# Counting a 16-bit copy of the gates in three of the ten steps of a median search

### Which function is being tuned?

```python
def reference(x, W1, W2):                       # x: (64, 256, 56, 56) fp32
    y = mean(group_norm(x, G=32), axis=1)       # (64, 3136)
    y = relu(y @ W1.T)                          # W1: (196, 3136)
    y = sigmoid(y @ W2.T)                       # W2: (3136, 196)
    idx = argsort(abs(y), axis=1)[:, :1568]     # the smaller half of the 3136 gates
    y[rows, idx] = 0.0
    return x + broadcast(y over the 256 channels)
```

### What was edited?

After each sigmoid ScalarE also copies the upper 16 bits of every gate, read as bf16 at a stride of two, to a dense bf16 tile. That tile takes the place of the `ranks` tile, which is used only behind the search. Steps 1, 2 and 3 of each search count this copy; step 0 and steps 4 to 9 count the fp32 gates as before. Step 1 waits for the copy.

```diff
 BITS, STEPS = 3, 10
+HIGH_STEPS = STEPS - -(-16 // BITS)          # 4
...
         ranks = sb("ranks", [P, PIECE], I16)
+        high_gates = ranks[:].bitcast(BF16)
...
+            def keep_high(pair):
+                act.wait_ge(gate_made, pair + 1)
+                sc.copy(high_gates, upper(gates[:])).then_inc(high_made, 1)
...
-                 (A, 0), (E, 0), (Z, 0), (D, 0, 0), (D, 0, 1), (R, 2, 0), ...
+                 (A, 0), (E, 0), (Z, 0), (HG, 0), (D, 0, 0), (D, 0, 1), (R, 2, 0), ...
-                 (R, 5, 0), (Z, 1), (V, 4), (D, 1, 0), ...
+                 (R, 5, 0), (Z, 1), (HG, 1), (V, 4), (D, 1, 0), ...
-                 ... (G, 1, 6), (Z, 2), (D, 2, 0), (V, 6), ...
+                 ... (G, 1, 6), (Z, 2), (HG, 2), (D, 2, 0), (V, 6), ...
-                 ... (Z, 3), (G, 2, 10), (G, 2, 11), (D, 3, 0), ...
+                 ... (Z, 3), (HG, 3), (G, 2, 10), (G, 2, 11), (D, 3, 0), ...
...
             def count(pair, k):
                 if k == 0:
                     dve.wait_ge(gate_made, pair + 1)
-                v.tensor_scalar(ties, gates[:], value[k], None, ALU.is_lt, ALU.add,
+                if k == 1:
+                    dve.wait_ge(high_made, pair + 1)
+                values = high_gates if 0 < k < HIGH_STEPS else gates[:]
+                v.tensor_scalar(ties, values, value[k], None, ALU.is_lt, ALU.add,
                                 accum_out=below).then_inc(counted, 1)
```

More of the change, by code:

```diff
@@ L209, in gate_kernel @@
         gate_made = sem("gate_made")
+        high_made = sem("high_made")
         part_made = sem("part_made")
@@ L643, in _ @@
             R, U0, U, Q, V, K = sum_rows, keep_pilot, keep_means, square, variance_of, keep_pixels
-            A, E, Z, D, G = parts, relu, sigmoid, split, copy_spread
+            A, E, Z, HG, D, G = parts, relu, sigmoid, keep_high, split, copy_spread
             run([(R, 0, 0), (R, 0, 1), (U, 0), (V, 0), (K, 0), (R, 1, 0), (R, 1, 1), (U, 1), (V, 1), (K, 1),
-                 (A, 0), (E, 0), (Z, 0), (D, 0, 0), (D, 0, 1), (R, 2, 0), (U0, 2), (Q, 2, 0, 2), (R, 2, 1),
+                 (A, 0), (E, 0), (Z, 0), (HG, 0), (D, 0, 0), (D, 0, 1), (R, 2, 0), (U0, 2), (Q, 2, 0, 2), (R, 2, 1),
                  (U, 2), (Q, 2, 2, 3), (R, 3, 0), (Q, 2, 3, 4), (U0, 3), (Q, 3, 0, 1), (V, 2), (Q, 3, 1, 2),
@@ L650, in _ @@
                  (R, 4, 1), (U0, 4), (Q, 4, 0, 1), (K, 3), (Q, 4, 1, 3), (A, 1), (U, 4), (E, 1), (Q, 4, 3, 4),
-                 (R, 5, 0), (Z, 1), (V, 4), (D, 1, 0), (U0, 5), (Q, 5, 0, 1), (R, 5, 1), (D, 1, 1), (K, 4),
+                 (R, 5, 0), (Z, 1), (HG, 1), (V, 4), (D, 1, 0), (U0, 5), (Q, 5, 0, 1), (R, 5, 1), (D, 1, 1), (K, 4),
                  (Q, 5, 1, 2), (U, 5), (Q, 5, 2, 4), (R, 6, 0), (V, 5), (U0, 6), (Q, 6, 0, 2), (K, 5),
-                 (R, 6, 1), (Q, 6, 2, 3), (A, 2), (G, 1, 2), (U, 6), (E, 2), (Q, 6, 3, 4), (G, 1, 6), (Z, 2),
+                 (R, 6, 1), (Q, 6, 2, 3), (A, 2), (G, 1, 2), (U, 6), (E, 2), (Q, 6, 3, 4), (G, 1, 6), (Z, 2), (HG, 2),
                  (D, 2, 0), (V, 6), (G, 1, 7), (D, 2, 1), (R, 7, 0), (G, 1, 10), (U0, 7), (Q, 7, 0, 2),
                  (G, 1, 15), (R, 7, 1), (K, 6), (Q, 7, 2, 3), (U, 7), (Q, 7, 3, 4), (V, 7), (K, 7), (A, 3),
-                 (G, 2, 2), (E, 3), (G, 2, 5), (G, 2, 7), (Z, 3), (G, 2, 10), (G, 2, 11), (D, 3, 0), (G, 2, 12),
+                 (G, 2, 2), (E, 3), (G, 2, 5), (G, 2, 7), (Z, 3), (HG, 3), (G, 2, 10), (G, 2, 11), (D, 3, 0), (G, 2, 12),
                  (G, 2, 13), (G, 2, 14), (G, 2, 15), (D, 3, 1), (G, 3, 2), (G, 3, 5), (G, 3, 7), (G, 3, 10),
```

### What does the profiler show before the change?

One profiled execution on the slowest core, in us unless ns is written; L12 is line 12 of the kernel. 1 busy time (PEld: TensorE's weight loads), 2 busy tenths in 40 slices (PEclk: granted clock), 3 DMA queues, 4 the chain that ended last, 5 costly groups with the idle time before them and its releaser, 6 DMA issues.

```text
span 191.4 us, 3337 instructions; the slowest of 8 cores (186.0 to 191.4 us)
## 1 busy us (share of the span) xinstructions
PE 144.4 (75%) x1271; PEld 62.9 (33%) x1271; DVE 109.4 (57%) x284; ACT 74.1 (39%) x173; POOL 59.6 (31%) x60
## 2 busy tenths in 40 slices
PE   0049999998969699999999999999999731147200
PEld 0013454642323422554624452344463110011000
DVE  0049496003657559911546685995686877889400
ACT  2001112013858466846864673697002540013200
POOL 6000010103000436002302025862203989729910
PEclk9999999999999858888679698886978965555555
DMA  5999999999999999997999999999911688089997
GB/s 135 250 303 321 334 353 312 348 301 351 328 326 328 330 321 329 397 367 177 268 327 378 196 323 273 389 356 346 350 67 72 265 338 337 0 341 377 362 349 250
DMA packets 13432, 56.80 MB, mean 297 GB/s; under 512 B 1108, under 2 KB 2644, under 8 KB 13284
## 3 DMA queue, kind: packets, MB, share of 16 engines
q1 hardware_dynamic: 13128, 56.30, 88.1%
q10 hardware_dynamic: 288, 0.29, 0.6%
HBM read 30.90 MB, written 25.69 MB: 296 GB/s over the span
## 4 chain that ended last, share of the span: by engine, by line
PE 46%; DMA 15%; SPq 14%; DVE 10%; POOL 5%; issue 3%; ACT 2%; POOLq 1%; ACTq 0%
DMA xs<-x 15%; SPq L249 11%; PE net_bank L488 9%; PE sums_ps L332 9%; PE spread_ps L474 6%; PE net_bank L408 6%; PE stat_bank L381 5%; PE net_bank L440 5%; DVE marks L774 4%; POOL xs L700 4%; DVE xs L737 2%; SPq L279 2%; PE count_bank L448 2%; DVE count_consts L784 1%; DVE count_consts L779 1%
## 5 line engine op out<-in xcount | busy, mean ns | idle before, releaser
L488 PE MATMUL net_bank<-count_consts 128*128 128x512 f16 x145 | 42.9, 424 | 12.7 <-DMA count_consts<-count_table 12.1
L700 POOL TENSOR_TENSOR xs<-xs,gate_copy 128x784 f32<-128x784 f32 x22 | 40.4, 1850 | 31.8 <-ACT gate_copy L635 31.8
L737 DVE TENSOR_TENSOR xs<-xs,spread_ps 128x784 f32<-128x784 f32 x42 | 38.5, 967 | 10.0 <-PE spread_ps L474 9.8
L574 ACT ACTIVATE marks<-xs,small 128x1568 uint8<-128x1568 f32 x24 | 38.5, 1603 | 0.5
L774 DVE TENSOR_SCALAR_CACHE_REDUCE marks<-gates,count_consts 128x392 uint8<-128x392 f32 x40 | 24.8, 621 | 21.3 <-ACT gates L616 20.0
L332 PE MATMUL sums_ps<-xs,consts 128*32 128x392 f32 x256 | 30.3, 564 | 1.4 <-DMA xs<-x 1.3
L474 PE MATMUL spread_ps<-masks,count_consts 128*128 128x392 bf16 x64 | 21.8, 414 | 6.3 <-DVE masks L810 3.1
L488 PEld LDWEIGHTS net_bank<-count_consts 128*128 128x128 f16 x145 | 13.6, 109 | 29.4 <-DMA count_consts<-count_table 12.1
L748 DVE BATCH_NORM_STATS2 masks<-xs 128x6 f32<-128x392 f32 x32 | 15.2, 552 | 12.0 <-DMA count_consts<-count_table 12.0
L635 ACT COPY gate_copy<-spread_ps 128x392 f32<-128x392 f32 x22 | 10.4, 486 | 28.2 <-PE spread_ps L474 26.0
L779 DVE SCALAR_TENSOR_TENSOR count_consts<-count_bank,count_consts 128x16 int32<-128x16 f32 x40 | 7.0, 174 | 20.6 <-PE count_bank L448 20.5
(11 more groups left out here) (62 smaller groups left out, 110.3 us busy)
## 6 DMA issues: line engine op xcount, KB each, us to landing
xs<-x SPq DMA_DIRECT2D x32, 784.0 KB, 24.3
out<-xs SPq DMA_DIRECT2D x18, 784.0 KB, 12.4
out<-xs SPq DMA_DIRECT2D x5, 1568.0 KB, 6.2
w_sb<-w SPq DMA_DIRECT2D x1, 2352.0 KB, 27.6
out<-xs SPq DMA_DIRECT2D x5, 392.0 KB, 3.4
w_sb<-w SPq DMA_DIRECT2D x2, 784.0 KB, 29.1
out<-xs SPq DMA_DIRECT2D x1, 1176.0 KB, 6.0
w_sb<-w_rest SPq DMA_DIRECT2D x2, 392.0 KB, 29.9
```

Source lines behind the costliest of these rows:

```text
L488: t.matmul(bank[:, :], before, before.unsqueeze(1).to_broadcast([P, 4, P]), start=True, stop=True)
L574: sc.activation(unread, xs[:, n % SLOTS, t2, h * CUT:(h + 1) * CUT], ACT.Square, bias=minus_shift[n % 2], accum_out=squares[n % 2][:, j:j ...
L700: nc.gpsimd.tensor_tensor(values, values, gate, ALU.add).then_inc(pool_added, 1)
L737: v.tensor_tensor(values, values, gate, ALU.add).then_inc(added, 1)
```

### What were the times without the change?

| what | before |
|---|---|
| median of 3 runs | 191.25 us |
| profiled execution, span of the slowest core (core 4) | 191.4 us |
| spans of the 8 cores | 186.0 to 191.4 us |
| TensorE matmul busy | 144.4 us (75%) |
| VectorE busy | 109.4 us (57%) |
| ScalarE busy | 74.1 us (39%) |
| GpSimd busy | 59.6 us (31%) |
| chain that ended last, by engine | PE 46%, DMA 15%, SyncE's queue 14%, DVE 10%, POOL 5%, ACT 2% |
| 40 counts of the search (line 774) | 24.8 us busy on VectorE, 4% of the chain |

### What was expected?

The prediction took TensorE to bound three of the four searches and a chain of VectorE counts and small matmuls the last. Its terms gave 191.25 + 0.5 - 0 = 191.7 us, range 190.9 to 192.3 us.

### Faster or slower?

Slower: a run takes 1.2% more time than it did.

| what | before | after |
|---|---|---|
| median of 21 runs each, one series | 191.14 us (190.18 to 192.91) | 192.94 us (191.64 to 194.23) |
| ratio of after to before | | 1.012, 95% interval 1.0094 to 1.0147 |
| profiled execution, own time | | 192.98 us |
| its spans, cores 0 to 7 | 186.0 to 191.4 us | 185.1 to 191.2 us |
| median span of dies 0 and 1 | 187.5 and 188.3 us | 189.6 and 189.3 us |

The account below looks back on a forecast made before the run.

Parts of the forecast that it names:

- The direction: Whole kernel: slower than before was given a chance of 0.48, within 0.2% 0.37, faster 0.15.
- No gain from 16-bit gates: VectorE's twelve 16-bit counts: the operation, not gate width, keeps a count at 621 ns, so the gain is 0.
- No wait for the copy on VectorE: Second count of each search: it starts 1.4 us after the first, so it never waits for ScalarE's copy.
- The wait in the second search: Second search: the copy puts the variance read 0.6 to 0.7 us later, moving TensorE's next matmul by about 0.5 us.
- In the other three searches the copies fall into idle time of ScalarE: First, third and last search: ScalarE's copies were claimed to fit its idle time and add nothing.
- The sum, 0.5 us: Whole kernel: 0.5 us added by the second search's delay, 0 gained from the counts, 191.25 + 0.5 - 0 = 191.7 us.

### Why was the prediction wrong?

The forecast was 191.7 us in a range of 190.9 to 192.3 us; the kernel took 192.94 us, a ratio of 1.012 to the kernel before. The direction was forecast, the size was not. Two steps failed: the copies outside the second search were put at nothing, and the sum took the delay of TensorE at its own length, without a term for TensorE's clock.

**The main cause.** ScalarE works through a fixed list, and the new copy was put directly behind the sigmoid, ahead of ScalarE work for which TensorE waits: 0.97 us of waits in the second and third search, and with them more time of TensorE at 1.2 GHz. It is not the copy's 0.52 us on ScalarE as such and not the 16-bit counts. With all four copies and all 16-bit counts kept, and only the copies of the second and third search put behind the variance read and the spread copy, the kernel took 190.90 us, a ratio of 0.9956 (0.992 to 0.9993). With no copy and the counts reading the upper halves in place it took 190.93 us, 0.9958.

**No gain from 16-bit gates: right.** The argument was that the counting form of the operation, and not the width of the gates, sets the time, since a count took 621 ns and the plain comparison of the same operands 416 ns. The twelve bf16 counts took 621 ns, from a dense tile and at a stride of two. The Trainium skill, "VectorE: DVE Perf Modes", section "What auto-detection actually checks", asks for 16 bits in every tensor before two elements are packed in a read; the marks here are 8 bits wide, and the trace agrees. The Trainium skill, "SBUF — State Buffer", section "Who interferes with whom", leaves the form of `tensor_scalar` that writes out its accumulator out of the two-port modes; the 621 ns beside 416 ns agree. No count with 16-bit marks was run, so for 16-bit gates it is not shown which of the two, the form or the 8-bit marks, alone would keep the count at 621 ns.

**No wait for the copy on VectorE: right.** The forecast had the second count, 1.4 us behind the first, find the copy made. The twelve bf16 counts had 0.4 us of idle time before them in all, and no wait for the copy is named there.

**The wait in the second search: right in place and in length.** The forecast had about 0.5 us at a small matmul, the pilot matmul for the mean of image 5, whose bank ScalarE's variance read frees. It was 0.56 us on all eight cores.

**"In the other three searches the copies fall into idle time of ScalarE": wrong for the third.** There ScalarE has to empty a PSUM bank, a part of TensorE's output memory, with a copy for GpSimd before TensorE can spread a further piece of the gates. The new copy made that one later, the spread matmuls waited 0.27 us more, and GpSimd's coefficients, which follow its adds in its own list, came late for 0.14 us more. The 0.27 us is on all eight cores of the changed kernel, the 0.14 us on seven. With the copy in the third search alone the kernel was slower by 0.74% (0.28 to 1.2%). ScalarE does have gaps there; what counts is who waits for each of its rows.

**The sum, 0.5 us: too small.** The waits themselves add up to 0.97 us, 0.5% of the time. The measured loss is 2.3 us (1.8 to 2.8). The rest goes with TensorE's clock. TensorE has almost no idle time in this stretch (busy for 7.95 of 8 us), so time at 1.2 GHz is paid for: five of the spare matmuls that only keep TensorE busy, in a row, took 2.27 us where the clock was low and 1.24 us where it was not. From the pilot matmul of image 5 to the matmuls for that image's means it is 4.85 us on cores of the kernel before without a low stretch there and 6.1 us on those with one; the change has 6.25 to 6.5 us on all eight cores. On cores 0 to 3 the kernel before pays for such a stretch either there or in the 22 us behind it; the changed kernel pays in both. With the second search's wait, 19 of 24 cores had low clock both from 88 to 96 us and from 96 to 118 us; without it, 2 of 36 (for the kernel before cores 0 to 3 alone: the others lay on a die with a lower clock in that profile and were low in both). Over all executions counted, the mean granted clock was 0.851 before and 0.842 after the change.

Removing the second search's wait alone, by making its copy behind the variance read, brought the ratio from 1.012 to 1.0017 (0.9989 to 1.0045), 1.0% for a wait of 0.3%. With the copy in the second search alone the ratio was only 1.0037 (1.0007 to 1.0068), but the time is that of the slowest core; the average core became 1.4 us longer (0.9 to 1.9), with a mean clock of 0.842 beside 0.851. Across the cores of the kernel before, a clock lower by 0.009 goes with a span longer by 1.0 us (the slope over its 30 executions of one series is 115 us for a clock of 1); 0.56 + 1.0 = 1.6 us, an estimate, is near the 1.4 us.

**What stays open.** Why a delay of half a microsecond goes with a further low stretch was not found. Keeping TensorE at work in the waits, with three more matmuls, left the low clock on 6 of 8 cores and the ratio at 1.0151 (1.0086 to 1.0215), so idle time in the waits is not the reason. Where the low stretches lie rests on one profiled execution of each kernel; that the clock is lower with the second search's wait rests on all executions. For the third search's copy alone the average core is longer by 0.6 us, with a margin of 0.7 us, and its mean clock of 0.848 beside 0.851 is within the noise, so it is not shown by them that it costs more than its 0.41 us of waits, though the ratio of the slowest core, 1.0074 with an interval from 1.0028 (0.5 us), says so by a small margin. The two kernels without waits measured 0.4% below the kernel before, with intervals that end at 0.9991 and 0.9993; their average core was shorter by 0.4 and 0.2 us, with margins of 0.8 and 0.5 us, so that a real gain is not shown either.

### What carries over to other kernels?

Work added to an engine that looks idle is free only if nothing behind it in that engine's order is waited for: for each row within the added duration, ask who waits for it, and put the new work behind the last of them. Before narrowing data for VectorE, look for the operation itself in both forms in the profile: a count at 621 ns beside a comparison at 416 ns on the same operands says that at this width the form costs a third of the time, and that narrowing the input alone may gain nothing. And where the granted clock differs from core to core, compare the mean span and clock of all cores over many executions, not the longest span of one.

### What did the runs show of the hardware?

- A comparison with a summed output takes 621 ns for 128x392, from fp32, from dense bf16 and from bf16 at a stride of two, and 414 to 423 ns from fp32 without the sum (means; the marks are 8 bits in all of them).
- ScalarE copies 128x392 bf16 read at a stride of two in 518 ns; the same read with a scale taken from SBUF took 609 to 634 ns (the split, before the change).
- TensorE's granted clock fell to 1.2 GHz for short stretches while TensorE was busy for 7.95 of 8 us (0.79 in that window). Whether a core had one such stretch or two behind the second sigmoid went with a shift of 0.56 us in the order of work, and three more matmuls in the shifted place did not change it (6 of 8 cores).
- With that shift the mean granted clock over 8 cores and all executions counted was 0.842, 0.842 and 0.839 in three kernels; without it 0.848 to 0.853 in five.
